# A Gelu mixture of experts: up products as three split passes of high and low parts in place of two fp32 passes

### Which function is being tuned?

```python
gate_scores = x @ Wg + bg                       # x: layer norm of h, 64 channels
_, idx = jax.lax.top_k(gate_scores, 2)
mask = jax.nn.one_hot(idx, 8).sum(axis=-2)
h = jax.nn.gelu(jnp.einsum('td,edh->teh', xf, W1) + b1[None], approximate=False)
y = jnp.einsum('teh,ehd->ted', h, W2) + b2[None]
out = jnp.einsum('ted,te->td', y, mf)
```

### What was edited?

The weights `w1` and the normed tokens `xn` are each split in a high part, which is the value cast to F32R, and a low part, which is the rest. The up product becomes three F32R products (high by high, low by high, high by low) for each half, in place of one fp32 product for each half. ScalarE and VectorE make the parts of `w1` once, at the stage's start, and TensorE waits for them; VectorE makes the parts of `xn` for each pair, right behind `xn`. The scores still use `xn` itself.

```diff
-        xn = sb("xn", [P, T])
+        xn, xh, xl = sb("xn", [P, T]), sb("xn_high", [P, T], F32R), sb("xn_low", [P, T], F32R)
+        wh, wl = one("w1_high", [P, NE * FH], F32R), one("w1_low", [P, NE * FH], F32R)
...
+        parted, high_made, low_made = sem("w1_parted"), Count(sem("xn_high"), 2), Count(sem("xn_low"), 2)
...
             act.wait_ge(params_loaded, 16)
+            nc.scalar.activation(wh[:, :], par("w1"), ACT.Copy).then_inc(parted, 1)
             nc.scalar.activation(sel[:, :], par("sel_mask"), ACT.Copy, scale=FAR).then_inc(ready, 1)
...
             dve.wait_ge(cleared, 2)
+            dve.wait_ge(parted, 1)
+            nc.vector.tensor_tensor(wl[:, :], par("w1"), wh[:, :].bitcast(F32), ALU.subtract).then_inc(parted, 1)
...
                 nc.vector.tensor_tensor(xn[n % 2][:, :], xc[:, :], sq[:, :], ALU.mult).then_inc(xn_made.sem, 1)
+                wait(dve, xn_made, i, n)
+                nc.vector.tensor_copy(xh[n % 2][:, :], xn[n % 2][:, :]).then_inc(high_made.sem, 1)
+                wait(dve, high_made, i, n)
+                nc.vector.tensor_tensor(xl[n % 2][:, :], xn[n % 2][:, :], xh[n % 2][:, :].bitcast(F32), ALU.subtract).then_inc(low_made.sem, 1)
...
             pe.wait_ge(ready, 1)
+            pe.wait_ge(parted, 2)
...
                 if e == 0:
-                    wait(pe, xn_made, i, p)
+                    wait(pe, low_made, i, p)
                 wait(pe, gelu, i, p * NE + e - 2)
-                for q in range(2):
-                    nc.tensor.matmul(U[e % 2][:, q, :], par.cols("w1", e * FH, (e + 1) * FH, D * q, D * (q + 1)),
-                                     xn[p % 2][D * q:D * (q + 1), :], start=True, stop=False)
+                for w, v in ((wh, xh), (wl, xh), (wh, xl)):
+                    for q in range(2):
+                        nc.tensor.matmul(U[e % 2][:, q, :], w[D * q:D * (q + 1), e * FH:(e + 1) * FH],
+                                         v[p % 2][D * q:D * (q + 1), :], start=w is wh and v is xh, stop=False)
```

More of the change, by code:

```diff
@@ L1596, in _ @@
         def _(dve):
-            prime(nc.vector, xn_made, scored, ranked, missed_made, added)
+            prime(nc.vector, high_made, low_made, xn_made, scored, ranked, missed_made, added)
             dve.wait_ge(params_loaded, 16)
             dve.wait_ge(cleared, 2)
+            dve.wait_ge(parted, 1)
+            nc.vector.tensor_tensor(wl[:, :], par("w1"), wh[:, :].bitcast(F32), ALU.subtract).then_inc(parted, 1)
             def norm(i, n):
```

### Where does the old version spend its time?

One profiled execution on the slowest core, in us unless ns is written; L12 is line 12 of the kernel. 1 busy time (PEld: TensorE's weight loads), 2 busy tenths in 40 slices (PEclk: granted clock), 3 DMA queues, 4 the chain that ended last, 5 costly groups with the idle time before them and its releaser, 6 DMA issues. The chain is left out here.

```text
span 6624.6 us, 90355 instructions
## 1 busy us (share of the span) xinstructions
PE 5482.4 (83%) x28459; PEld 3649.7 (55%) x28459; DVE 3342.4 (50%) x4942; ACT 3172.8 (48%) x4668; POOL 2343.2 (35%) x1661
## 2 busy tenths in 40 slices
PE   2454455399999999999999999989544999889999
PEld 1121233277777777777777777733211433378888
DVE  3545431355555555555555555522442444377777
ACT  0333332266666666666666666656202444434443
POOL 6676600345544554454445544400131222200000
PEclk9776777699999999999999999989877999999999
DMA  1111113111111111111111111011002000000000
GB/s 37 33 29 33 34 54 121 49 48 49 52 46 48 46 55 46 48 46 55 47 48 46 53 47 48 20 40 34 24 32 69 20 19 19 28 23 19 10 19 13
DMA packets 201004, 265.78 MB, mean 40 GB/s; under 512 B 79808, under 2 KB 84288, under 8 KB 200160
## 3 DMA queue, kind: packets, MB, share of 16 engines
q1 hardware_dynamic: 181888, 243.72, 12.3%
q0 software_dynamic: 18688, 17.07, 1.4%
HBM read 202.92 MB, written 57.74 MB: 39 GB/s over the span
## 5 line engine op out<-in xcount | busy, mean ns | idle before, releaser
L1385 PE MATMUL attn_logits<-attn_psi_high,attn_fq_high 128*128 128x512 f32 (+1 forms) x3072 | 1322.7, 431 | 64.9 <-POOL attn_psi_low L1100 56.2
L1279 DVE TENSOR_REDUCE attn_nmax<-attn_logits 128x1 f32<-128x512 f32 x1024 | 705.7, 689 | 1283.1 <-PE attn_logits L1385 1267.7
L1100 POOL TENSOR_TENSOR attn_psi_low<-attn_psi,attn_psi_high 128x1536 fp32r<-128x1536 f32 x256 | 894.5, 3494 | 1229.6 <-ACT attn_psi_high L1177 1229.6
L1385 PE MATMUL attn_logits<-attn_psi_high,attn_fq_low 128*128 128x512 f32 (+1 forms) x3072 | 1211.9, 395 | 0.0
L1385 PE MATMUL attn_logits<-attn_psi_low,attn_fq_high 128*128 128x512 f32 (+1 forms) x3072 | 1210.3, 394 | 0.0
L1187 ACT ACTIVATE attn_prob<-attn_logits,attn_nmax 128x512 f32<-128x512 f32 x1024 | 701.9, 685 | 822.6 <-DVE attn_nmax L1279 821.1
L1385 PEld LDWEIGHTS attn_logits<-attn_psi_high,attn_fq_high 128*128 128x128 f32 (+1 forms) x3072 | 578.5, 188 | 328.1 <-issue 125.2
L1265 DVE SCALAR_TENSOR_TENSOR attn_psi<-attn_fk,attn_coef_c,attn_psi 128x512 f32<-128x512 f32 (+1 forms) x768 | 699.9, 939 | 105.3 <-POOL attn_fk L1080 53.9
L1385 PEld LDWEIGHTS attn_logits<-attn_psi_high,attn_fq_low 128*128 128x128 f32 (+1 forms) x3072 | 576.8, 188 | 134.7
L1385 PEld LDWEIGHTS attn_logits<-attn_psi_low,attn_fq_high 128*128 128x128 f32 (+1 forms) x3072 | 583.6, 190 | 107.0 <-issue 15.1
L1336 PE MATMUL attn_turning<-sb_params_attn,attn_prob 128*128 128x128 f32 x4096 | 616.8, 272 | 5.9 <-ACT attn_prob L1187 3.5
(11 more groups left out here) (387 smaller groups left out, 8034.4 us busy)
## 6 DMA issues: line engine op xcount, KB each, us to landing
attn_raw<-qk SPq DMA_DIRECT2D x128, 128.0 KB
attn_raw<-qk SPq DMA_DIRECT2D x128, 112.0 KB
tokens<-qkv_qkv SPq DMA_DIRECT2D x16, 768.0 KB, 3.4
attn_raw<-qk SPq DMA_DIRECT2D x128, 96.0 KB
attn_raw<-qk SPq DMA_DIRECT2D x128, 80.0 KB
token_emb<-hash_tables,token_idx POOLq DMA_INDIRECT x512, 2.5
qk<-qkv_qk SPq DMA_DIRECT2D x16, 512.0 KB
attn_raw<-qk SPq DMA_DIRECT2D x128, 64.0 KB
```

The source lines that it names most:

```text
L1100: nc.gpsimd.tensor_tensor(psi_lo[g % 2][:, :, :], psi[g % 2][:, :, :], psi_hi[g % 2][:, :, :].bitcast(F32), ALU.subtract).then_inc(psi_low ...
L1279: nc.vector.tensor_reduce(nmax[:, g % 2, t:t + 1], L[t][:, :], AX, ALU.max, negate=True).then_inc(maxes.sem, 1)
L1385: last = nc.tensor.matmul(L[t][:, :], a[n % 2][0:w, c, tt], b[g % 2][0:w, c, :], start=c == 0 and b is psi_hi and a is fq_high, stop=c == ...
```

### How long did it take before?

| what | value |
|---|---|
| time, median of 3 executions | 6631.08 us (6626.47 to 6641.41) |
| profiled execution, its own time | 6626.22 us |
| its span | 6624.6 us |
| first and last up product of the stage, start | 4347.0 us, 4690.7 us |
| 4400 to 4530 us: PE busy | 124.31 us of 130 |
| 4400 to 4530 us: ACT busy | 79.66 us |
| 4400 to 4530 us: DVE busy | 35.16 us |
| 4400 to 4530 us: granted clock | 1.00 |

### What was predicted before the run?

TensorE was taken to bound the Gelu stage, busy 124.31 of 130 us. A saving of 15 less 3 is 12 us, giving 6619 us, or 6616 with fuller overlap; it took 6618, range 6607 to 6631.

### What happened to the run time?

About level: a run takes 0.16% less time than it did.

| | before | changed |
|---|---|---|
| median of 20 executions each | 6634.47 us | 6622.43 us |
| span of the profiled execution | 6624.6 us | 6611.3 us |
| Gelu stage in it, first ScalarE operation to the end of the last addition | 370.54 us | 360.63 us |
| pair, first up product to that of the next pair, the two lengths that alternate | 21.42 and 22.86 us | 20.59 and 22.03 us |
| slot, first up product to what follows the fourth | 4.95 us | 4.54 us |

The ratio is 0.9984, 95% interval 0.9976 to 0.9992: about 10.6 us faster (5.3 to 15.9). Of the 13.3 us between the two profiled spans, 9.9 lie in the Gelu stage; the other 3.4 lie in stages that did not change. The pairs have two lengths, mostly because in every other second slot ScalarE loads a table (1.28 us) between the first up product and the first Gelu; such a slot took 6.30 us and takes 5.89.

A forecast was written before the change was run, and what follows sets the result against it.

The forecast's parts named there:

- the three ways: Whole kernel against the one before: faster by over 0.2% chance 0.48, within 0.2% 0.41, slower 0.11.
- The two halves run side by side.: Up product on TensorE: passes of both halves overlap, so three split passes should cost 0.72 us.
- The way to slower: Halves of the F32R passes do not overlap: 1.92 us an expert, kernel 6721 us; chance of slower 0.11.
- An expert falls from 1.20 to 0.96 us.: Up product and mask product of one unhindered expert on TensorE: 1.20 us falls to about 0.96.
- ScalarE becomes the limit, and only the first and the last up product count: 4.39 us a slot.: Slot of four experts: two Gelus of 2.20 us fill the middle; 4.39 instead of 4.95 us, saving 18 us.
- Weight loads, one after the other, may make it 1.06 us an expert and the saving 12 us in place of 18.: TensorE, eight loads an expert instead of six: if one by one, a slot takes 4.59 us, 12 us saved.
- the average of the two, 15 us: Saving over 32 slots, set between 18 us and the 12 us with weight loads one by one.
- The split of the weights adds 1.5 us.: Start of the Gelu stage: splitting the weights adds some 1.5 us.
- VectorE costs 1.5 us in the first pair and nothing later.: VectorE's two new operations, about 0.69 us, come well before TensorE needs them, except the first pair: about 1.5 us.

### Why was the prediction right in its time, and which of its terms were off?

The main cause of the outcome is that three F32R passes for each half take less TensorE time than one fp32 product: an expert's up product that follows another without a stop takes 0.93 us in place of 1.09. Of that 0.16 us for each of the four experts of a slot (half of a pair's eight), 0.64 in all, the slot kept 0.41 us (4.95 to 4.54); most of the rest is the second expert's share, lost in the wait for the first expert's Gelu. Over the 32 slots of 16 pairs 0.41 us is 13.1 us; the split of the weights at the start gave back 1.3. Measured were 10.6 us (5.3 to 15.9) on the whole kernel and 9.9 in the profiled stage, whose first pair of sequences was slower by 1.1 for a reason that stays open; the prediction said 6618 us from 6631, the longer series gave 6622 from 6634. The gain is 0.16%: the likeliest of the three ways, faster by over 0.2% (0.48), did not come, and the next, within 0.2% (0.41), did.

- *The two halves run side by side.* Right. The passes start in twos, one for each half, 0.23 us apart, and with the two loops exchanged, so that one half's passes stand ahead of the other's in the program, a slot took the same 4.54 us. The way to slower, halves one after the other at 1.92 us an expert, did not come. The Trainium skill, "TensorE: Matmul & The Clock Gate", section "The mechanism", says that tiles on different rows work concurrently and that weight loads for them are pulled ahead of products in flight; the traces agree, with two passes in 0.23 us and the loads of a first expert's second passes starting at 4505.09, ahead of their products at 4505.32. It also says that products start and end strictly in program order; the run with the loops exchanged shows the contrary for tiles on different rows.
- *An expert falls from 1.20 to 0.96 us.* This is the step that was mis-sized. The 1.20 was read from the first expert of a slot, and a first expert takes about 0.1 us more than one that follows its like without a stop; no run shows what that consists of. With Gelu on half of the tokens, the kernel before shows experts at 1.09 us without a stop. The changed kernel shows 1.04 for the first and 0.93 for the next. So the saving is 0.16 us, not 0.24: the prediction set a first expert before against one without a stop after.
- *ScalarE becomes the limit, and only the first and the last up product count: 4.39 us a slot.* Right in part; the slot took 4.54, because the first and the last up product took 1.04 and 1.09 us, not 0.96, while the two Gelus between took 2.12, not 2.20. From each expert's start to the next, a slot took 1.20, 1.37, 1.19 and 1.19 us before, and 1.04, 1.37, 1.04 and 1.09 changed: Gelu swallowed the second expert's gain, 0.16 us, but the third kept 0.15, since at 1.04 us it takes about as long as a Gelu. With Gelu on half of the tokens in both kernels the change was worth about 0.50 us a slot, with the whole 0.41. Only with a single pass for each half was the third expert held up too (1.00 us); a slot then fell to 3.62 us, or 3.92 to 4.00, where one that goes with all four up products would have been 2.7.
- *Weight loads, one after the other, may make it 1.06 us an expert and the saving 12 us in place of 18.* No sign of it: with eight loads an expert still took 0.93. That the average of the two, 15 us, lay near the 13.1 that 32 slots saved is chance: the better one was sized too large, and averaging in loads that cost nothing made up for most of that.
- *The split of the weights adds 1.5 us.* Right: TensorE's first product came 1.47 us later after ScalarE's first operation, and 1.31 of it was left at the first up product.
- *VectorE costs 1.5 us in the first pair and nothing later.* The second half is right: in the steady state the parts were done at 4506.24 us, and the first up product that reads them came at 4516.40. The first is wrong: in the first pair the score products need only the normed tokens, and while they ran and were ranked, the parts were made (the low part was done at 4336.04 us, the first up product came at 4343.59).

### What carries over to other kernels?

Read the cost of a repeated product from one that follows its like without a stop; the first after a wait or after other work is dearer, here 1.20 us against 1.09, and a saving computed from it to a product without a stop was too large by half (0.24 us for 0.16). Where two engines hand two buffers back and forth, write the slot as a chain (first product, the other engine's two operations, last product): with one pass in place of three it foretold 3.6 to 4.0 us, and 3.62 to 4.00 came, where the sum of the four products said 2.7. List the starts as well: they show which product loses its gain to the wait: here the second of four, at 1.37 us with either kind of product. And look at the clock before taking more work off TensorE: with two thirds of the split passes gone the granted clock was 0.90 and the stage as long as before they went.

### What did the runs show of the hardware that was not expected?

- By the names in the records, TensorE starts a product of the upper 64 rows ahead of earlier ones of the lower 64 rows: with three passes of one half in front of three of the other in the program, they still started in twos every 0.23 us.
- Two F32R passes of 512 columns on different 64 rows took 0.23 us together, about what one on all 128 rows takes (0.24); an fp32 product of both halves took 0.86 us by an estimate (an expert's 1.09 less 0.23 for its one F32R pass), so three split passes at 0.70 are about a fifth cheaper.
- With one split pass in place of three, where TensorE stood waiting for Gelu for up to 2.10 us in a slot, the granted clock was 0.90 over 250 us of the stage; with three, and waits of up to 1.65 us, it was 1.00. In the stretches at the lower level the eight products that score the experts took 1.89 us in place of 1.06, and the stage took 361.14 us, as long as with three passes (360.63). That the waits brought the clock down is not shown.
